# First attention: a new order of each engine's work in its slots, and a rearranged prologue

**Profiler page.** The page is one execution under the profiler, slowest core; times in us unless marked ns, Lnnn a source line. Parts: engine busy times, 40 slices in busy tenths (PEclk is TensorE's granted clock), DMA queues, the critical chain, the costliest instruction groups (busy, mean ns, idle before and its releaser), DMA issues.

```text
span 743.8 us, 23281 instructions
## 1 busy us (share of the span) xinstructions
PE 678.6 (91%) x9147; PEld 567.6 (76%) x9152; DVE 545.0 (73%) x1649; ACT 387.3 (52%) x845; POOL 435.1 (58%) x559
## 2 busy tenths in 40 slices
PE   3789999999999999999999998999999999998785
PEld 2577878878887888888888877888888888875454
DVE  5666766867866866766786656687887887887996
ACT  2334345345345444443443533556666666766896
POOL 2666846845755766675585452446556555542775
PEclk9599999999999999999999999999999999999999
DMA  9311011011011011011001020000000000000011
GB/s 271 94 46 37 2 35 54 15 35 41 5 46 52 5 35 43 11 49 35 24 13 35 31 67 10 12 6 11 6 11 4 4 8 4 4 1 2 23 42 51
DMA packets 26765, 23.80 MB, mean 32 GB/s; under 512 B 7148, under 2 KB 23356, under 8 KB 26680
## 3 DMA queue, kind: packets, MB, share of 16 engines
q1 hardware_dynamic: 25864, 22.25, 10.6%
q10 hardware_dynamic: 816, 0.36, 0.2%
HBM read 10.25 MB, written 2.10 MB: 17 GB/s over the span
## 4 chain that ended last, share of the span: by engine, by line
PE 66%; DVE 16%; POOL 9%; issue 5%; ACT 3%; DMA 1%; SPq 0%; ACTq 0%; DVEq 0%
PE bank L1224 6%; PE bank L1820 5%; PE bank L1182 5%; PE bank L1204 5%; PE bank L1087 5%; PE bank L1853 4%; POOL a_kr L721 3%; DVE a_turned L801 3%; PE bank L1089 3%; POOL a_k_turned L719 3%; PE bank L1088 3%; PE bank L1186 3%; PE bank L1131 3%; PE bank L1215 2%; PE bank L1838 2%
## 5 line engine op out<-in xcount | busy, mean ns | idle before, releaser
L707 POOL TENSOR_TENSOR a_turned<-a_turned,a_rope 128x512 f32<-128x512 f32 x63 | 82.5, 1310 | 106.4 <-DVE a_turned L801 106.4
L972 ACT CAST a_qb<-a_qr 128x512 bf16<-128x512 f32 x64 | 39.9, 624 | 94.5 <-POOL a_qr L708 94.5
L708 POOL TENSOR_TENSOR a_qr<-a_straight,a_turned 128x512 f32<-128x512 f32 x64 | 81.6, 1276 | 4.9
L798 DVE TENSOR_TENSOR a_straight<-bank,a_rope 128x512 f32<-128x512 f32 x63 | 42.8, 679 | 50.8 <-PE bank L1089 48.9
L848 DVE TENSOR_REDUCE a_am<-bank 128x6 bf16<-128x462 f32 (+1 forms) x96 | 50.3, 581 | 28.1 <-PE bank L1140 28.1
L719 POOL TENSOR_TENSOR a_k_turned<-a_k_turned,a_rope 128x308 f32<-128x308 f32 x61 | 47.9, 786 | 36.2 <-DVE a_k_turned L811 36.1
L1204 PE MATMUL bank<-a_vs,a_probs 77*64 77x65 f32 x2048 | 67.9, 223 | 0.2 <-DVE x_all L866 0.2
L1204 PEld LDWEIGHTS bank<-a_vs,a_probs 77*64 77x64 f32 x2048 | 62.9, 137 | 4.8 <-DVE x_all L866 0.3
L1224 PE MATMUL bank<-a_wo,a_oTn 128*128 128x128 f32 x512 | 64.1, 278 | 0.6 <-ACT a_oTn L997 0.6
L1182 PE MATMUL bank<-a_qr,a_kr 64*77 64x128 f32 x960 | 61.9, 281 | 0.0
L1224 PEld LDWEIGHTS bank<-a_wo,a_oTn 128*128 128x128 f32 x512 | 59.9, 191 | 1.8 <-ACT a_oTn L997 0.8
(11 more groups left out here) (268 smaller groups left out, 1939.4 us busy)
## 6 DMA issues: line engine op xcount, KB each, us to landing
a_vs<-a_stage SPq DMA_DIRECT2D x16, 312.8 KB
out<-x_all SPq DMA_DIRECT2D x16, 128.0 KB, 1.8
x_all<-in_x_dram SPq DMA_DIRECT2D x7, 256.0 KB, 6.4
a_vs<-a_stage SPq DMA_DIRECT2D x4, 308.8 KB
a_mask_in<-in_mask SPq DMA_DIRECT2D x16, 77.0 KB, 5.7
a_wv<-in_ctx SPq DMA_DIRECT2D x16, 77.0 KB
a_ctx_in<-in_ctx SPq DMA_DIRECT2D x8, 128.0 KB
a_vs<-a_stage SPq DMA_DIRECT2D x4, 211.2 KB
```

The source lines that it names most:

```text
L707: steps.link(nc.gpsimd.tensor_tensor(tv, tv, rope[:, 1:2, :].broadcast_to([128, 4, S]), ALU.mult))
L708: nc.gpsimd.tensor_tensor(qr[P][:, 2 * k:2 * k + 2, :, :].rearrange("p t j s -> p (t j) s"), sv, tv, ALU.subtract if made else ALU.add).th ...
```

**Old kernel.**

| | before |
| --- | --- |
| median of 3 runs | 746.63 us (745.71 to 754.88) |
| the profiled execution, its time and its span | 745.81 us, 743.8 us |
| PE (matmul) busy | 678.6 us, 91% |
| DVE busy | 545.0 us, 73% |
| POOL busy | 435.1 us, 58% |
| ACT busy | 387.3 us, 52% |

**Reference program.**

```python
Q = (q @ Wq).reshape(b, ql, N_HEAD, QK_DIM)
K = (k @ Wk).reshape(b, kl, N_HEAD, QK_DIM)
V = (v @ Wv).reshape(b, kl, N_HEAD, V_DIM)
Q, K = (rope(Q), rope(K))
scale = QK_DIM ** 0.5
attn = jnp.einsum('bqhd,bkhd->bhqk', Q / scale, K)
attn = jnp.where(mask[:, None, :, :] == 0, -INF, attn)
attn = jax.nn.softmax(attn, axis=-1)
out = jnp.einsum('bhqk,bkhd->bqhd', attn, V).reshape(b, ql, N_HEAD * V_DIM)
return out @ Wo
...
x = x + _L0_xattn_ref(_layernorm(x, axis=-1), ctx_1024, ctx_1024, L0_xattn_Wq, L0_xattn_Wk, L0_xattn_Wv, L0_xattn_Wo, mask_BxSxS2_ik0)
```

**Change tried.** In the slots, each engine's list is reordered. In an even slot the output projection of the batch before goes ahead of the third query group, and the score maxima between the third and the fourth; turn_maxima comes behind the values. In an odd slot turn_maxima comes ahead of the last key task and of the row transposes, and ACT's fold_in ahead of their copy. The eight key tasks of four batches are spread 2, 4, 1, 1 over the slots where they were 1, 4, 1, 2; the first slots get 4, 4, 2, 2 in place of 2, 5, 3, 2. Statistics come at the start of an even slot, and small tiles of the row norms exist twice. In the prologue, the first four key tasks are single fp32 matmuls from an fp32 copy of the contexts and the unsplit wk, the split of wk moves to the end, the second pair's rows are normalised and turned earlier, and matmuls on a zero tile (idle_products, 107 in all, results unused) stand between TensorE's products.

```diff
--- before.py
+++ after.py
...
@@ -484,11 +486,23 @@
...
     KEY_TASKS += [(q, 0, 4, i, i + 1) for q in range(1, B // 4) for i in range(TILES)]
-    KEY_SLOT = {0: range(4, 6), 1: range(6, 11), 2: range(11, 14), 3: range(14, 16)}
+    KEYS, LATE_KEYS = {0: range(4, 8), 1: range(8, 11), 2: range(12, 14), 3: range(14, 16)}, {1: range(11, 12)}
     for q in range(1, B // 4 - 1):
-        for s, at, n in ((0, 0, 1), (1, 1, 4), (2, 5, 1), (3, 6, 2)):
-            KEY_SLOT[4 * q + s] = range(8 + 8 * q + at, 8 + 8 * q + at + n)
-    EARLY = 3
+        n = 8 + 8 * q
+        KEYS[4 * q], KEYS[4 * q + 1], LATE_KEYS[4 * q + 1] = range(n, n + 2), range(n + 2, n + 5), range(n + 5, n + 6)
+        KEYS[4 * q + 2], KEYS[4 * q + 3] = range(n + 6, n + 7), range(n + 7, n + 8)
+    def front_keys(b):
+        return KEYS[0][:2] if b == 0 else ()
+    def keys_in(b):
+        return KEYS[0][2:] if b == 0 else KEYS.get(b, ())
+    def late_keys(b):
+        return LATE_KEYS.get(b, ())
 
...
@@ -497,14 +511,14 @@
...
             values = [] if u is None else [("V", u, 0), ("V", u, 1)]
-            keys = [("K", n) for n in KEY_SLOT.get(b, ())]
+            tasks = lambda ns: [("K", n) for n in ns]
             queries = [("Q", p + 1, k) for k in range(4)] if p + 1 < PAIRS else []
...
             if b % 2 == 0:
-                yield from queries + values + keys
+                yield from queries[:2] + tasks(front_keys(b)) + queries[2:] + values + tasks(keys_in(b))
             else:
-                yield from keys[:EARLY] + values + ([("X", p + 2)] if p + 2 < PAIRS else []) + keys[EARLY:]
+                yield from tasks(keys_in(b)) + values + tasks(late_keys(b)) + ([("X", p + 2)] if p + 2 < PAIRS else [])
 
...
@@ -684,6 +698,7 @@
...
         steps = Steps(pool, pool_step)
+        nc.gpsimd.memset(idle[:], 0.0).then_inc(idle_set, 1)
         for i in range(2):
...
@@ -722,20 +737,27 @@
...
         pre(0)
+        pre(1)
         for k in range(Q_GROUPS):
...
             rope_keys(n)
-        pre(1)
 
...
             if j == 0:
-                if more:
-                    for k in range(Q_GROUPS):
-                        rope_turn(p + 1, 1 - P, k)
                 if more_pre(p):
                     pre(p + 2)
-            for n in KEY_SLOT.get(b, ()):
+                if more:
+                    rope_turn(p + 1, 1 - P, 0)
+                    rope_turn(p + 1, 1 - P, 1)
+                for n in front_keys(b):
+                    rope_keys(n)
+                if more:
+                    rope_turn(p + 1, 1 - P, 2)
+                    rope_turn(p + 1, 1 - P, 3)
+            for n in keys_in(b):
+                rope_keys(n)
+            for n in late_keys(b):
                 rope_keys(n)
...
@@ -748,28 +770,31 @@
...
             dve.wait_ge(masks_in[P], 16 * (p // 2) + 16)
+            if p > 1:
+                dve.wait_ge(s_full[0], FOLD_COUNT(2 * p - 3) + 1)
             steps.link(nc.vector.tensor_scalar(am[P][:, :, 0:KL], mask_in[P][:], 0.0, MASKED, ALU.is_equal, ALU.mult))
-            steps.did(nc.vector.tensor_reduce(kept[:], am[P][:, :, 0:KL], AX, ALU.max))
+            steps.did(nc.vector.tensor_reduce(kept[P][:], am[P][:, :, 0:KL], AX, ALU.max))
 
...
@@ -869,6 +894,7 @@
...
         statistics(0)
+        statistics(1)
         normalised_rows(0)
...
@@ -881,55 +907,54 @@
...
         first_queries(3)
+        for n in range(4):
+            (first_keys if n in MADE else rope_keys)(n)
+        masks(1, 1)
+        normalised_rows(1)
+        maxima(0, 0, 0)
+        split_turned(("C",))
+        split_turned(("X", 1))
         dve.wait_ge(keys_split, 1)
         nc.vector.tensor_tensor(wk_lo[:], wk[:], wk_hi[:].bitcast(F32), ALU.subtract).then_inc(keys_split, 1)
-        for n in range(4):
-            (first_keys if n in MADE else rope_keys)(n)
-        statistics(1)
-        masks(1, 1)
-        split_turned(("C",))
-        maxima(0, 0, 0)
-        normalised_rows(1)
-        split_turned(("X", 1))
 
...
         def slot(b, p, P, j, more):
-            first, keys = b == 0, KEY_SLOT.get(b, ())
-            if j == 0:
-                if last_pair(p):
-                    t["start"].rows(dve, steps, 0)
-                    t["ffn_weights"].quantise(dve, steps, pa[0])
-                    next(second)
-                if more:
-                    rope_queries(p + 1, 1 - P, 0)
-                    rope_queries(p + 1, 1 - P, 1)
+            first = b == 0
+            if j == 0 and last_pair(p):
+                t["start"].rows(dve, steps, 0)
+                t["ffn_weights"].quantise(dve, steps, pa[0])
+                next(second)
                 maxima(b + 1, P, 1)
-                if last_pair(p):
-                    t["ffn_weights"].add_lora(dve, steps, pa[0])
+                t["ffn_weights"].add_lora(dve, steps, pa[0])
+                residual(b - 1)
+                next(second)
+                normalise(b)
+            elif j == 0:
+                if more_pre(p):
+                    statistics(p + 2)
+                rope_queries(p + 1, 1 - P, 0)
+                rope_queries(p + 1, 1 - P, 1)
+                for n in front_keys(b):
+                    rope_keys(n)
                 if not first:
                     residual(b - 1)
+                rope_queries(p + 1, 1 - P, 2)
+                maxima(b + 1, P, 1)
+                rope_queries(p + 1, 1 - P, 3)
+                normalise(b)
+                for n in keys_in(b):
+                    rope_keys(n)
+            else:
                 if last_pair(p):
                     next(second)
-                if more:
-                    rope_queries(p + 1, 1 - P, 2)
-                    rope_queries(p + 1, 1 - P, 3)
-                normalise(b)
-                for n in keys:
+                for n in keys_in(b)[:2]:
                     rope_keys(n)
                 if more_pre(p):
-                    statistics(p + 2)
                     masks(p + 2, P)
-            else:
-                for n in keys[:2]:
+                residual(b - 1)
+                for n in keys_in(b)[2:]:
                     rope_keys(n)
-                if more_pre(p):
-                    normalised_rows(p + 2)
-                if last_pair(p):
-                    next(second)
-                for n in keys[2:EARLY]:
-                    rope_keys(n)
-                residual(b - 1)
                 if last_pair(p):
...
@@ -941,9 +966,12 @@
...
                 if more_pre(p):
+                    normalised_rows(p + 2)
+                for n in late_keys(b):
+                    rope_keys(n)
+                if more_pre(p):
                     split_turned(("X", p + 2))
-                for n in keys[EARLY:]:
-                    rope_keys(n)
         slots(slot)
...
@@ -954,6 +982,8 @@
...
                 last = nc.scalar.copy(xT_hi[:], bank[:, 0:2 * S])
+            if name == ("X", 0):
+                nc.scalar.copy(ctxT_first, bank[:, at:at + 2 * KL])
             for to, n in runs_of(name):
...
@@ -1007,15 +1037,15 @@
...
         nc.scalar.copy(wv_hi[:], wv[:]).then_inc(values_split, 1)
-        nc.scalar.copy(wk_hi[:], wk[:]).then_inc(keys_split, 1)
         values_in(0, 0)
...
             cast_queries(0, 0, k)
+        values_in(0, 1)
         cast_keys(0)
-        values_in(0, 1)
         transposed(("C",))
+        transposed(("X", 1))
         fold_in(0)
-        transposed(("X", 1))
+        nc.scalar.copy(wk_hi[:], wk[:]).then_inc(keys_split, 1)
 
...
@@ -1055,10 +1085,10 @@
...
                     values_in(u, 1)
+                if more:
+                    fold_in(b + 1)
                 if more_pre(p):
                     transposed(("X", p + 2))
-                if more:
-                    fold_in(b + 1)
                 if last_pair(p):
...
@@ -1098,6 +1128,13 @@
...
                 last.then_inc(a_full[TASK["Q", p, k][0]], 1)
+        def project_first_keys(n):
+            bank = empty(pe, ("K", n))
+            for i in range(2):
+                last = nc.tensor.matmul(bank[:, 2 * KL * i:2 * KL * i + 2 * KL], wk[:, 256 * n + 128 * i:256 * n + 128 * i + 128],
+                                        ctxT_first, start=True, stop=True)
+            last.then_inc(a_full[TASK["K", n][0]], 1)
 
...
@@ -1224,84 +1261,110 @@
...
 
+        def idle_products(n):
+            for _ in range(n):
+                nc.tensor.matmul(po[0][:, 0:256], idle[:, 0:128], idle[:, 128:384], start=True, stop=True)
+        pe.wait_ge(idle_set, 1)
+        idle_products(40)
         pe.wait_ge(t["ids_in"], 32)
         transposes(("X", 0))
+        idle_products(10)
         pe.wait_ge(weights_split, 2)
-        project_queries(0, (0, 1, 2, 3))
+        project_queries(0, (0, 1))
+        idle_products(5)
+        project_queries(0, (2,))
+        idle_products(6)
+        project_queries(0, (3,))
+        idle_products(16)
         pe.wait_ge(weights_in, WEIGHTS)
...
         project_values(0, 0)
+        idle_products(4)
```

(133 more changed lines are left out.)

**Predicted.** The prediction took TensorE to bound the first attention's slots, with only idle time to win back, and GpSimd's chain to run without a gap in the prologue. Sum: 746.6 - 5 (slots) - 1.5 (prologue) = 740 us, range 731 to 748 us.

**After the run.** Change in run time: -2.8%.

| | before | after |
| --- | --- | --- |
| median | 746.96 us (745.71 to 754.88, 4 runs) | 726.96 us (726.69 to 730.93, 4 runs) |
| ratio, 95% interval | | 0.9717 (0.9652 to 0.9781) |
| the profiled execution, its time and its span | 745.81 us, 743.8 us | 727.17 us, 725.3 us |
| PE busy | 678.6 us, 91% | 681.5 us, 94% |
| scores of slot 0 begin | 35.53 us | 35.09 us |

A forecast was written before the change was run, and what follows sets the result against it.

The forecast's parts named there:

- I count on 5 us of the 23.6: Slots, 40 to 440 us: of 23.6 us without TensorE work, the new order wins back 5 us.
- some of these waits will reappear elsewhere: Slots: the same DVE and GpSimd work remains, so some TensorE waits only move; the reason given for counting on 5 us.
- the 5.2 us that the prediction named for the score maxima: TensorE's waits for the score maxima over the whole span, 5.2 us; values put before the turned maxima were to fill them.
- The strongest way to the other side: Slots: next scores depend more tightly on DVE, costing TensorE 0.5 us in each of 30 slots; no prologue gain; 762 us.
- Forecast 1.5 us: Prologue: net gain of about 1.5 us, from three terms of about 1 us each less 1.5 us for splitting wk last.
- a higher clock for the first query products: Prologue, 10.04 to 13.73 us: fillers may let the query groups' products run at a higher clock, about 1 us gained.
- Less stretching of GpSimd's multiplication: Prologue: shuffle traffic had stretched GpSimd's multiplication from 1.30 to 2.24 us; perhaps 1 us gained.
- The loss by the late split of wk: Prologue, before slot 0: wk's copy of about 1 us and subtraction of 1.2 us now come last, 1.5 us lost.
- The 7.4 us less TensorE work for the first keys: Prologue: fp32 keys remove most of about 10 us of slow TensorE work, which did not stand on GpSimd's chain.

**Why the prediction was wrong.**

It forecast 740 us, with 731 to 748 us as the range; the kernel takes 726.96 us. The direction and the place were right, a size was not.

The main cause of the gain is the new order of the even slots. Before, TensorE made three query groups in a row into two banks, and the third had to wait until DVE had read the first. Now the output projection, 1.95 us of work that was ready anyway, stands between the second and the third group. With the even slots alone put back to the old order the kernel took 745.49 us, 18.5 of the 20 us back. With the projection alone put back it took 739.43 us, and each steady even slot was 1.0 us longer. With the new even order alone in the kernel before it took 734.26 us.

**"I count on 5 us of the 23.6" was the step that failed.** The prediction named the wait (11.3 us for the query shuffles), saw that the projection now stood in it, and then took about a fifth of the 23.6 us in which TensorE stood idle from 40 to 440 us, because "some of these waits will reappear elsewhere". Measured, the slots gave 17.2 us in place of 5. The wait for the shuffles fell from 11.3 to 1.4 us. From slot 4 to slot 29, with the same 4485 matmuls and a granted clock of 1.00 in both kernels, the time fell by 13.4 us, 1.03 us for each even slot, and the idle time in it from 16.7 to 6.1 us. Some waiting did reappear, 3.9 us for the normalised rows, but far less than went. (Of the 5.2 us that the prediction named for the score maxima, 3.5 us lay ahead of slot 0.) Two sizes were missed. First, no number stood behind the discount. A check was at hand: is the work that is put into the gap ready, is it longer than the gap, and does the engine that is waited for have time left? 1.95 us of ready work against a gap of 0.7 us, and a DVE that is busy for 73% of the time there, speak for nearly full gain. Second, the entered wait is too small a price. It was 0.71 us by the trace's reckoning, which counts from the modelled end of the matmul before; from start to start the place cost 0.87 us over the usual 0.12 us, and the even slots shrank by 1.0 us each.

The Trainium skill's page "Perfetto Trace Analysis", section "Identifying the Most-Contended Engine", says that matmul busy time is no good measure of how near TensorE is to its limit, because matmuls are pipelined. The trace agrees: from slot 4 to slot 29 the same 4485 matmuls are entered as 320.0 us before and 317.2 us after. So the idle time in the windows was not the whole of what could be won: 13.4 us were won there with 10.6 us less idle time.

**The strongest way to the other side, 762 us, named a real danger at too low a price.** It said that maxima behind a third query group make the next scores wait for DVE, 0.5 us in each of 30 slots. This is what happens when the projection is moved in the kernel before and nothing else: TensorE then waits 2.0 us in each of 15 even slots, and the kernel takes 791.21 us, 44 us more than before. In the change the danger is met by the other half of the move: the fourth query group and the values, 2.0 us of ready work by themselves, now stand between the score maxima and the turned maxima. The two moves are one: with both the kernel before takes 734.26 us, with one 791.21 us, and with the second taken out of the changed kernel 785.00 us. The prediction had listed both moves and treated them as two gains.

**The clock was not in the sum, and for most of the gain it need not be.** From slot 4 to slot 29 the granted clock was 1.00 in both kernels, so none of the 13.4 us won there is clock. In slots 0 to 3, where 3.7 us were won, the clock was below 1.00 in slots 0 and 3 before (0.92 and 0.90) and in slot 0 after (0.85); how much of the 3.7 us is clock stays open. Behind slot 29 it is clock: slot 30 took 13.29 us at 0.88 before and 12.17 us at 1.00 after. That part need not belong to the new order, since the changed kernel without its fillers, with the same slots, took 13.29 us at 0.87 there. In the kernels that wait 2.0 us in every even slot the clock is 0.86 to 0.91 from 34 to 400 us, and the changed kernel with such a wait put in lost 58 us with 29 us of waits.

**The prologue was near in its sum, by terms that missed both ways.** Forecast 1.5 us, measured 0.4 us at the start of slot 0 (which differs by up to 2 us between kernels with the same prologue), and nothing later: the changed slots with the old prologue took 727.78 us and began slot 29 at 417.34 us, against 417.33 us. Of the terms, a higher clock for the first query products was put at 1 us. They did run faster, one every 0.12 us in place of one every 0.21 us, but the first of them began 0.42 us later, at 11.82 us, behind the split of wq, and GpSimd's chain began only 0.25 us sooner. Less stretching of GpSimd's multiplication was put at 1 us as well; it took 2.24 us before and 2.25 us after. The chain as a whole ended 1.3 us sooner. The loss by the late split of wk was forecast at 1.5 us and is 2.6 us of waiting (with the split early the kernel took 724.80 us). The 7.4 us less TensorE work for the first keys did not show in the end, as forecast, since GpSimd's chain set the pace.

**The keys' spread and the odd slots** were lumped into the 5 us. Undone singly in the changed kernel they cost 0.7 and 5.6 us from slot 0 to slot 29. They do not add up with the even slots' share: from slot 4 to slot 29 all that is new besides the even slots' order is worth 3.1 us on top of it, and 0.3 us without it. The statistics' place is worth 1.3 us, all of it in slots 0 to 3, where the wait for the cast keys in slot 3 is 1.67 us with them late and 0.86 us with them early.

**What to carry to other kernels.**

Where an engine waits at the same place in every turn of a loop, look for work of its own that is ready and longer than the wait; moved there it can win the whole wait, and more than the profile enters for it. Then follow what the move delays: here one move alone cost 44 us and its partner turned that into a gain of 13.5 us, so moves of an order are tried as a set, not judged one by one. And price a wait of TensorE with the clock: read the granted clock of the stretch behind it.

**What the runs showed of the hardware that was not expected.**

TensorE's clock fell behind waits of only 2.0 us, but not behind each. Two kernels had such a wait in every even slot (two slots take about 28 us) with waits of 0.6 to 0.7 us besides: the one with the projection alone moved in the kernel before, and the one with the turned maxima ahead of the values in the changed kernel. Their granted clock was 0.89 and 0.91 from 160 to 400 us, against 1.00 in the kernels whose waits there were 0.2 to 1.2 us, and they lost 44 and 58 us, with 15 waits of 2.0 us in each. In the second, behind the wait that ends at 139.93 us the clock was 0.50 from 142 to 150 us, while behind the one that ends at 110.06 us it stayed at 1.00; even slots where it held were 2.0 us longer, those where it fell 3.4 to 5.2 us. What decides between the two was not found. The Trainium skill's page "TensorE: Matmul & The Clock Gate", section "Loop structure matters more than you think", marks a copy by DVE between groups of matmuls as not breaking the clock, where the next matmuls follow immediately. The trace agrees for waits of 0.7 us for DVE's read of a bank, which left the clock at 1.00 from slot 4 on; it shows besides that a wait of 2.0 us for DVE's maxima can break it.

What happens ahead of a stretch seems to matter too. In the old slots behind the new prologue, waits of 0.77 and 1.73 us in slot 0 were followed by a granted clock of 0.64 and 0.68, and the slot took 20.5 us. Behind the old prologue the same two waits were followed by 1.00, and the slot took 16.4 us. With wk split early and 30 more fillers in the 3.7 us wait ahead of slot 0, the clock stayed at 1.00 from 26 to 40 us and slot 0 took 15.4 us.

The granted clock of a profile's first microseconds can't be relied on. From 8 to 14 us it is entered as 1.00 in the kernel before, but the first query products, of 256 columns, follow one another every 0.21 us there (from 11.75 to 13.89 us), and every 0.12 us from 14.74 us on, as in the slots. The spacing of equal products tells the clock where the entry does not.
